# Splitting the row maxima after their transpose instead of before it

## The edit

VectorE no longer splits the maxima. TensorE transposes row_max as it is (16 columns). ScalarE multiplies the transposed bank by -1 into a float32r tile, the high part; VectorE then computes the low part from the same bank and that tile, and counts up nm_row, which frees the bank and releases the DMAs. Two DMAs, one for each part, lay the rows into the stack. VectorE's job moves from steps 10 and 20 to steps 13 and 22.5.

```diff
-DVE_JOBS = [... (10, "max", 0), (20, "max", 1), ...]
+DVE_JOBS = [... (13, "max", 0), (22.5, "max", 1), ...]
...
-        nm_parts = [sb(f"nm_parts{g}", [P, 2, HG, T], F32R) for g in range(GROUPS)]
-        nm_rows = [sb(f"nm_rows{g}", [2 * HG * T, P], F32R) for g in range(GROUPS)]
+        nm_high = [sb(f"nm_high{g}", [HG * T, P], F32R) for g in range(GROUPS)]
+        nm_low = [sb(f"nm_low{g}", [HG * T, P], F32R) for g in range(GROUPS)]
...
             # SyncE, load_max_rows
-                    sp.dma_start(stack[row.par(d)][ALIBI_ROWS:ALL_ROWS, 0, g * HG:(g + 1) * HG, :].bitcast(F32),
-                                 nm_rows[g][:].bitcast(F32)).then_inc(nm_loaded[g], 16)
+                    for part, rows in enumerate((nm_high[g], nm_low[g])):
+                        sp.dma_start(stack[row.par(d)][ALIBI_ROWS + part:ALIBI_ROWS + part + 1, 0, g * HG:(g + 1) * HG,
+                                                       :].bitcast(F32), rows[:].bitcast(F32)).then_inc(nm_loaded[g], 16)
...
             # ScalarE, copy_max_rows
-                    await_count(act, nm_loaded[g], 16 * n)
+                    await_count(act, nm_loaded[g], 16 * 2 * n)
                     act.wait_ge(nmt_ready, 2 * n + g + 1)
-                    act.copy(nm_rows[g][:], bank_of("max", g)[0:2 * HG * T, 0:P]).then_inc(nm_row, 1)
+                    act.mul(nm_high[g][:], bank_of("max", g)[0:HG * T, 0:P], -1.0).then_inc(nm_high_done, 1)
...
             # VectorE, maxima
+                if idx == 0:
+                    await_count(dve, nmt_ready, 2 * (row.b - 1) + g + 1)
                 dve.wait_ge(m_ready, STEPS * row.b + r + 1)
...
-            def split_max(row, d, g):
-                if row.has(d):
-                    n = row.b + d
-                    await_count(dve, nmt_ready, 2 * (n - 1) + g + 1)
-                    dve.wait_ge(m_used, STEPS * n + UNIT_BANKS * (g + 1))
-                    dve.tensor_scalar(nm_parts[g][:, 0, :, :], row_max[g][:], -1.0, None,
-                                      ALU.mult).then_inc(nm_high, 1)
-                    dve.wait_ge(nm_high, 2 * n + g + 1)
-                    dve.scalar_tensor_tensor(out=nm_parts[g][:, 1, :, :], in0=row_max[g][:], scalar=-1.0,
-                                             in1=nm_parts[g][:, 0, :, :].bitcast(F32), op0=ALU.mult,
-                                             op1=ALU.subtract).then_inc(nm_split, 1)
+            def max_low(row, d, g):
+                if row.has(d):
+                    n = row.b + d
+                    dve.wait_ge(nm_high_done, 2 * n + g + 1)
+                    dve.scalar_tensor_tensor(out=nm_low[g][:], in0=bank_of("max", g)[0:HG * T, 0:P], scalar=-1.0,
+                                             in1=nm_high[g][:].bitcast(F32), op0=ALU.mult,
+                                             op1=ALU.subtract).then_inc(nm_row, 1)
...
             # TensorE, weight_scores
-                    pe.wait_ge(nm_loaded[g], 16 * (n + 1))
+                    pe.wait_ge(nm_loaded[g], 16 * 2 * (n + 1))
...
             # TensorE, transpose_max
-                    pe.wait_ge(nm_split, 2 * n + g + 1)
-                    pe.transpose(bank_of("max", g)[0:2 * HG * T, 0:P],
-                                 nm_parts[g][:].bitcast(F32).rearrange("p a h t -> p (a h t)"),
+                    pe.wait_ge(m_used, STEPS * n + UNIT_BANKS * (g + 1))
+                    pe.transpose(bank_of("max", g)[0:HG * T, 0:P], row_max[g][:].rearrange("p h t -> p (h t)"),
                                  ident[:]).then_inc(nmt_ready, 1)
```

More of the change, by code:

```diff
@@ L53 @@
 DVE_JOBS = [(-28, "bn1", 0), (-27, "moments1", 0), (-25, "shift1", 0), (-18.5, "x", 0), (-16.5, "qk", 0),
-            (-14.5, "qk", 1), (-12.5, "qk", 2), (-8.5, "qk", 3), (10, "max", 0), (20, "max", 1),
+            (-14.5, "qk", 1), (-12.5, "qk", 2), (-8.5, "qk", 3), (13, "max", 0), (22.5, "max", 1),
             (22.5, "tails", 0), (26.5, "tails", 1), (31.5, "tails", 2), (37.5, "norm", 0), (38, "tails", 3),
@@ L192, in build @@
         m_used = sem("m_used")
-        nm_high = sem("nm_high")
-        nm_split = sem("nm_split")
+        nm_high_done = sem("nm_high_done")
         nmt_ready = sem("nmt_ready")
@@ L785, in last_tails @@
                     add_tails(dve, LAST, pair)
-            work = {"tails": last_tails, "shift1": shift_first, "shift2": shift_second, "bn1": first_statistics, "moments1": first_moments, "x": x_low, "qk": qk_low, "max": split_max, "norm": normalise,
+            work = {"tails": last_tails, "shift1": shift_first, "shift2": shift_second, "bn1": first_statistics, "moments1": first_moments, "x": x_low, "qk": qk_low, "max": max_low, "norm": normalise,
                     "y": residual, "bn2": second_statistics, "moments2": second_moments}
```

## The computation

```python
h = tanh(concat(emb1[x // 128], emb2[x % 128]) @ W.T + b)      # 32 x 512 tokens, 64 channels
h = h + attn(layernorm(h))
h = h + layernorm(h) @ weight.T + bias

def attn(x):                                                   # 8 heads of 32
    wei = einsum('bhtd,bhsd->bhts', q, k) * scale + slopes * (s - t)
    wei = softmax(where(s <= t, wei, -inf), axis=-1)
    return einsum('bhts,bhsd->bhtd', wei, v) @ Wo + bo
```

## Where the time went without the edit

| what | value |
|---|---|
| median of 3 runs | 953.41 us |
| profiled execution, its own time | 949.35 us |
| its span | 947.6 us |
| PE busy | 871.3 us, 92% |
| DVE busy | 758.6 us, 80% |
| ACT busy | 697.9 us, 74% |
| POOL busy | 693.8 us, 73% |
| chain that ended last | PE 74%, DVE 10%, ACT 7%, SPq 4%, DMA 2%, issue 2% |
| granted clock of TensorE | 0.964 |

### Profiler output for the unedited kernel

One profiled execution on the slowest core, in us unless ns is written; L12 is line 12 of the kernel. 1 busy time (PEld: TensorE's weight loads), 2 busy tenths in 40 slices (PEclk: granted clock), 3 DMA queues, 4 the chain that ended last, 5 costly groups with the idle time before them and its releaser, 6 DMA issues.

```text
span 947.6 us, 22944 instructions
## 1 busy us (share of the span) xinstructions
PE 871.3 (92%) x7495; PEld 621.9 (66%) x7495; DVE 758.6 (80%) x3072; ACT 697.9 (74%) x1540; POOL 693.8 (73%) x839
## 2 busy tenths in 40 slices
PE   2769999999999999999999999999999999999984
PEld 2656667666666666666676666666667676676653
DVE  4437889888888888988888888888888888898752
ACT  3334787777887887777788788777778878877663
POOL 7100887878888878887887888788788887888840
PEclk9875999999999999999999999999999999999987
DMA  5745555565556655556455655556555565555300
GB/s 164 259 106 135 116 124 118 128 141 124 118 118 139 141 123 118 119 134 140 113 126 120 141 135 125 118 118 139 134 120 118 127 141 132 117 121 124 75 7 12
DMA packets 84797, 116.70 MB, mean 123 GB/s; under 512 B 30852, under 2 KB 34500, under 8 KB 83908
## 3 DMA queue, kind: packets, MB, share of 16 engines
q1 hardware_dynamic: 84680, 115.25, 51.7%
HBM read 9.09 MB, written 4.26 MB: 14 GB/s over the span
## 4 chain that ended last, share of the span: by engine, by line
PE 74%; DVE 10%; ACT 7%; SPq 4%; DMA 2%; issue 2%; DVEq 0%; ACTq 0%
PE m_bank L852 18%; PE o_bank L887 15%; PE s_bank L870 15%; PE b_bank L953 6%; PE l_bank L900 6%; DVE unused L678 5%; PE a_bank L932 3%; PE b_bank L972 3%; SPq L364 3%; ACT inv_sum L539 2%; ACT log_sum L531 2%; DVE nm_parts L689 2%; DVE nm_parts L692 2%; ACT probs L491 2%; PE a_bank L921 2%
## 5 line engine op out<-in xcount | busy, mean ns | idle before, releaser
L678 DVE CUSTOM_DVE_ANT_0 unused<-m_bank,causal 128x512 bf16<-128x512 f32 (+3 forms) x1024 | 453.2, 484 | 88.0 <-PE m_bank L852 83.2
L491 ACT ACTIVATE probs<-s_bank 128x512 f32<-128x512 f32 x640 | 370.0, 597 | 83.1 <-PE s_bank L870 81.8
L419 POOL TENSOR_SCALAR_AFFINE_SELECT probs<-probs 128x640 f32<-128x640 f32 (+2 forms) x384 | 173.1, 482 | 199.9 <-ACT probs L491 198.9
L852 PE MATMUL m_bank<-stack 98*128 98x512 f32 (+3 forms) x1024 | 303.5, 359 | 15.5 <-DMA stack<-stack 7.9
L870 PE MATMUL s_bank<-stack 100*128 100x512 f32 (+3 forms) x1024 | 273.2, 329 | 22.1 <-ACT probs L491 21.8
L852 PEld LDWEIGHTS m_bank<-stack 98*128 98x128 f32 x1024 | 178.2, 194 | 152.2 <-issue 97.5
L304 POOL TENSOR_TENSOR tail<-probs 128x768 f32<-128x768 f32 x124 | 227.5, 1834 | 10.3
L870 PEld LDWEIGHTS s_bank<-stack 100*128 100x128 f32 x1024 | 185.1, 191 | 46.1 <-issue 29.0
L887 PE MATMUL o_bank<-probs,values 128*32 128x512 f32 (+3 forms) x2048 | 190.8, 445 | 1.9 <-DVE mixed L721 1.9
L307 POOL TENSOR_TENSOR tail<-tail,probs 128x512 f32<-128x512 f32 x124 | 159.3, 1284 | 9.7
L310 POOL TENSOR_TENSOR tail<-tail,probs 128x256 f32<-128x256 f32 x124 | 90.6, 731 | 9.7
(11 more groups left out here) (104 smaller groups left out, 1114.1 us busy)
## 6 DMA issues: line engine op xcount, KB each, us to landing
stack<-nat SPq DMA_DIRECT2D x768, 128.0 KB, 2.3
stack<-codes_scratch SPq DMA_DIRECT2D x3, 2048.0 KB, 9.5
out_dram<-out_sb SPq DMA_DIRECT2D x32, 128.0 KB, 2.3
probs<-codes_scratch SPq DMA_DIRECT2D x4, 256.0 KB, 6.1
probs<-codes_scratch SPq DMA_DIRECT2D x1, 1024.0 KB, 10.5
stack<-nm_rows SPq DMA_DIRECT2D x64, 16.0 KB
probs<-in_L_attn_Wq_dram SPq DMA_DIRECT2D x2, 64.0 KB, 4.5
probs<-in_L_attn_Wk_dram SPq DMA_DIRECT2D x2, 64.0 KB, 4.1
```

Of the source, the lines that this page charges most:

```text
L419: ins = pool.affine_select(out=part, in_=part, compare_op=ALU.is_ge, fill=0.0, base=0, pattern=[[0, width], [1, P]], channel_multiplier=-1)
L491: act.activation(probs[:, g, half, k, :], s_bank[idx % 2][:], ACT.Exp).then_inc(exp_done, 1)
L678: ins = dve.tensor_tensor_reduce(out=unused[:, r % 2, col:col + extent * P], in0=src[:, col:col + extent * P], in1=causal[:, SEQ - extent ...
L852: ins = pe.matmul(dst[:, col:col + extent * P], st[0:ALIBI_ROWS, 0, head, diag:diag + P], st[0:ALIBI_ROWS, 1, head, 0:extent * P], start=T ...
```

## Expected

The prediction took TensorE to set the pace, with VectorE one bank behind. It summed 953.4 - 12 for the split's relief + 3 for later rows to about 944 us, range 924 to 967 us.

## Timing with the edit

New time over old: 0.9957, so close to no change.

| what | before | after |
|---|---|---|
| median of 11 runs each, beside one another | 951.3 us | 947.34 us |
| range | 950.04 to 957.3 | 944.46 to 950.96 |
| ratio, 95% interval | | 0.9957 (0.9938 to 0.9975) |
| profiled execution, span | 947.6 us | 945.0 us |
| DVE busy | 758.6 us | 721.5 us |

A forecast was written before the change was run, and what follows sets the result against it.

The forecast's parts named there:

- The split holds TensorE up, and taking it away is worth 12 us: VectorE's split between two banks of maxima: it seems to hold TensorE up; removing it gives -12 us.
- not by 18: VectorE's net gain over the kernel: 37 us of split removed, 19 us of low part added, 18 us gained.
- not two thirds: Share of VectorE's 18 us expected to come through, part of its lag hiding behind TensorE: -12 us.
- the chain's 38 us on the split: Two nm_parts lines, each 2% of the 947.6 us span: about 38 us, roughly what all 64 pairs last.
- 0.58 us removed per group, 37 us in all: VectorE's two split operations, 0.398 and 0.177 us at the median, go: 0.58 us a group, 37 us in all.
- The low part costs 0.29 us: VectorE's added scalar_tensor_tensor over 128 columns of the transposed bank: estimated 0.29 us, 64 times, 19 us.
- no change: ScalarE's multiply replaces a copy of 0.24 us over the same 128 columns: no change in time.
- The transpose waits for less: TensorE's transpose waits only for maxima that its own next bank needs anyway; no separate size given.
- The costs: 0.1 us a row, 3 us in all, for the rows that land later: Maximum rows pass ScalarE, VectorE, then two DMAs before the weight bank: charged 0.1 us a row, 3 us in all.
- Nothing sure is left of the rows' slack of 1.3 us: Group 0's rows before the weight bank: second DMA 0.65, low part 0.3, VectorE's turn perhaps 0.5 use the 1.3 us slack.
- a gain of over 1%: Whole kernel faster by over 1%: chance 0.45, against 0.31 for within 1% and 0.24 for slower by over 1%.

## Afterwards

### Why the prediction was right in direction, and its sum was too kind

The main cause of the measured outcome: the change took 0.41 us a row off TensorE's path, and gave 0.26 us of it back through two slower hand-overs, so that a row went from 26.38 to 26.23 us and the kernel from 951.3 to 947.3 us. The 0.41 us was VectorE's split of group 1's maxima (the group whose split falls where one row ends and the next begins), stretched by a wait for GpSimd. Moving one GpSimd addition by one step in the kernel before, with the split left where it was, gave the whole relief: 937.4 us beside 951.2, 25.97 us a row.

- *The split holds TensorE up, and taking it away is worth 12 us.* The size was right: with the split made for the first row only, the kernel took 936.6 us beside 949.3. That it came out of this sum was luck, as two errors cancelled: VectorE's busy time fell by 37 us and not by 18, and TensorE could use about a third of that, not two thirds. The forecast spread the gain over both groups. It read the chain's 38 us on the split as all 64 pairs; in the chain stand 30 pairs, all of group 1, most of them of 1.3 us. In the chains group 0's transpose stood at the same place before and after, and what group 1 could give was set by TensorE's own work in that stretch, 4.24 us against 4.67 with the detour.
- *0.58 us removed per group, 37 us in all.* This term was mis-sized by the use of medians, which fell on the shorter durations, those of group 0. The two operations had means of 505 and 408 ns, 58 us in all, since 91 of the 128 operations took over 0.3 us, each until a GpSimd addition had ended. The Trainium skill has this in "SBUF — State Buffer", section "Who interferes with whom": a VectorE instruction with two SBUF inputs contends with a GpSimd instruction that reads SBUF, one in a 2-port mode, such as tensor_scalar can enter, contends with GpSimd, and the one that issues later blocks until the other has finished. The trace agrees, with every long operation beginning after a GpSimd addition and ending 0.02 to 0.04 us after it; and the low part, which has one SBUF input, kept its 0.25 to 0.28 us in the middle of a GpSimd addition. That the first operation, a tensor_scalar, ran in a 2-port mode is not shown by any run here; that it waited for GpSimd is.
- *The low part costs 0.29 us.* It took 0.261 us. ScalarE's multiply took 0.25 us where the copy had taken 0.24, so "no change" there was right.
- *The transpose waits for less.* True, and worth nothing: before, it had waited for the split in 2 cases, 1.1 us in all.
- *The costs: 0.1 us a row, 3 us in all, for the rows that land later.* This is the step that failed: the costs came to 0.26 us a row, about 7 us in all, as the kernel gained 11.4 us with both taken away (939.8 us beside 951.2) and 4.0 with them. Only the way of the rows to group 0's weight bank was costed. The shared PSUM bank was not: it used to come back with ScalarE's copy, and now comes back with VectorE's low part, which for group 1 stands behind a whole bank of maxima. The next projection waited 10.4 us in 30 rows for it. With that low part put ahead of the bank of maxima the row fell from 26.23 to 26.00 us, and the kernel took 941.7 us beside 949.3.
- *Nothing sure is left of the rows' slack of 1.3 us.* Right: the second DMA's landing held a weight bank in 34 cases, 12 us of waits of weight loads. Not all of it reached the row: with group 0 put back as it was the row fell by 0.13 us, and by 0.03 where group 1's low part already stood ahead of the bank of maxima. In the row that was followed VectorE's turn came 1.1 us after the high part, not 0.5; the landing took 1.8 us at the median, not 2.3.

So 951.3 us less 11.4 for the relief, with 7.4 of it given back, is the 947.3 us that was measured; the forecast had 12 off and 3 back. It held a gain of over 1% for the likeliest, and the gain was 0.43%. That the change's busy-time saving does not decide is shown: the change relieved VectorE by 37 us for a gain of 0.43%, the moved addition by 11 us for 1.5%.

What stays open: how the 0.26 us divides between the two hand-overs. In the row periods, of one execution each, taking away the wait for the shared bank alone gives 0.23 us, taking away the later rows alone 0.13, and both 0.26, as if they partly hid one another. By the times they look equal and add up: beside the kernel before, the change took 4.0 us less, the kernel with either one taken away 7.6 us less, and the one with both 11.4 us less. The intervals of these times, some 0.2 to 0.35% to either side, do not decide it.

### What to carry to other kernels

When an operation of one size shows several durations, ask what it waits for inside the instruction, before replacing it: here the cheaper cure was to move another engine's job by one step. When an operation takes over the last read of a shared buffer, cost the buffer's return along with the result's arrival: the engine that now counts it free does so at its own place in its own order. And bound a relief by the path that takes over, TensorE's own work in that stretch, not by the time saved on the relieved engine.

### What the hardware showed that was not expected

A VectorE scalar_tensor_tensor over 16 columns, both tensors in SBUF, took 0.174 us when GpSimd was quiet and about 0.66 us when a GpSimd addition of 0.73 us was under way, and the profile counts that wait as busy time. The same kind of operation with one of its two tensors in PSUM was not held up: 0.246 to 0.279 us in 64 cases, 61 of them during a GpSimd addition. Putting a GpSimd addition one step later took the second operation to 0.174 to 0.178 us in all 64 cases, and 1.5% off the whole kernel.
